# Filling products at eight more places in TensorE's order of stages

**Trace summary.** The page is one execution under the profiler, slowest core; times in us unless marked ns, Lnnn a source line. Parts: engine busy times, 40 slices in busy tenths (PEclk is TensorE's granted clock), DMA queues, the critical chain, the costliest instruction groups (busy, mean ns, idle before and its releaser), DMA issues.

```text
span 339.5 us, 5358 instructions
## 1 busy us (share of the span) xinstructions
PE 299.6 (88%) x1786; PEld 194.3 (57%) x1786; DVE 213.9 (63%) x817; ACT 156.0 (46%) x365; POOL 111.4 (33%) x133
## 2 busy tenths in 40 slices
PE   8978778787797999659899999988999999998994
PEld 5865445453654785327585557534655675655661
DVE  0165365897989758999653596799724853845222
ACT  2522336214125302322548663385887224669671
POOL 2151102341764513344412022553420331462222
PEclk9999788979979589996959999999999999999999
DMA  8970000000300000000000000000000000000000
GB/s 261 385 282 4 0 0 0 2 1 2 90 1 3 1 2 0 1 0 2 1 0 3 0 0 2 0 3 0 22 2 1 1 2 22 2 0 0 24 1 24
DMA packets 3404, 9.72 MB, mean 29 GB/s; under 512 B 600, under 2 KB 2108, under 8 KB 3120
## 3 DMA queue, kind: packets, MB, share of 16 engines
q1 hardware_dynamic: 2800, 8.61, 7.2%
q10 hardware_dynamic: 576, 0.77, 0.8%
HBM read 8.63 MB, written 0.74 MB: 28 GB/s over the span
## 4 chain that ended last, share of the span: by engine, by line
PE 54%; DVE 27%; issue 9%; POOL 6%; ACT 3%; POOLq 0%; DVEq 0%; ACTq 0%
PE PS L713 10%; PE PS L730 8%; PE PS L445 5%; PE PS L421 4%; POOL roots L1337 4%; PE PS L628 3%; DVE stats L948 3%; PE PS L615 3%; PE PS L458 2%; PE PS L691 2%; PE PS L508 2%; PE PS L427 2%; DVE probs L1095 2%; PE PS L518 2%; DVE u L1164 2%
## 5 line engine op out<-in xcount | busy, mean ns | idle before, releaser
L909 ACT ACTIVATE hid_room<-PS,b1f 128x363 f32<-128x363 f32 x128 | 62.7, 566 | 40.4 <-PE PS L713 27.0
L1337 POOL TENSOR_TENSOR roots<-roots,mhalf 121x6 f32<-121x6 f32 x24 | 35.0, 1458 | 86.4 <-DVE roots L963 61.2
L713 PE MATMUL PS<-x5T,w1s 128*128 128x364 f32 x256 | 56.1, 355 | 2.3 <-ACT hid_room L909 1.6
L713 PEld LDWEIGHTS PS<-x5T,w1s 128*128 128x128 f32 x256 | 41.7, 193 | 18.6 <-issue 9.1
L1433 POOL TENSOR_TENSOR pack<-pack 128x363 f32<-128x363 f32 x28 | 23.6, 844 | 68.8 <-DVE pack L1285 68.8
L730 PE MATMUL PS<-hid_room,pack 128*64 128x363 f32 x256 | 45.3, 478 | 0.0
L1285 DVE SCALAR_TENSOR_TENSOR pack<-PS,pack,gate_room 128x363 f32<-128x363 f32 x32 | 19.0, 592 | 32.9 <-PE PS L730 29.6
L730 PEld LDWEIGHTS PS<-hid_room,pack 128*64 128x64 f32 x256 | 16.3, 136 | 17.9 <-issue 13.7
L445 PE MATMUL PS<-xT,pack 128*64 128x182 f32 x180 | 18.8, 373 | 3.1 <-DVE res L1106 3.1
L445 PEld LDWEIGHTS PS<-xT,pack 128*64 128x64 f32 x180 | 14.8, 159 | 7.3 <-DVE res L1106 3.7
L615 PE MATMUL PS<-u 128*121 128x363 f32 (+2 forms) x72 | 15.9, 372 | 0.3 <-DVE u L1164 0.2
(11 more groups left out here) (242 smaller groups left out, 564.6 us busy)
## 6 DMA issues: line engine op xcount, KB each, us to landing
pack<-in_pack SPq DMA_DIRECT2D x1, 2036.0 KB, 13.4
pack<-in_pack SPq DMA_DIRECT2D x1, 1556.0 KB, 17.1
xnat<-in_x_nat SPq DMA_DIRECT2D x3, 336.0 KB
xT<-in_x_T SPq DMA_DIRECT2D x4, 189.0 KB, 5.8
pack<-in_pack SPq DMA_DIRECT2D x1, 703.0 KB, 9.0
out_dram<-outb SPq DMA_DIRECT2D x4, 168.0 KB
pack<-in_pack SPq DMA_DIRECT2D x1, 609.0 KB, 7.2
pack<-in_pack SPq DMA_DIRECT2D x2, 256.0 KB, 3.9
```

What stands on the lines that cost most here:

```text
L713: last = mm(PS[bank][:, 0:TW], w1s[:, part, e, 128 * c:128 * (c + 1)], x5T[pair % 2][:, h, :], start=(part == 0), stop=(part == 1))
L909: act(hid[:, e % 2, h, c, :], PS[UP_BANKS[HC * UNITS * pair + k]][:, 0:TT], ACT.Gelu, bias=b1f[:, HC * e + c:HC * e + c + 1]).then_inc(ac[ ...
L1337: P.tensor_tensor(s["rstd"][:, :], s["ve"][:, :], mhalf[0:TP, :], ALU.pow).then_inc(ln_rs[n], 1)
```

**Timings so far.**

| | before |
|---|---|
| median of 3 runs, us | 341.49 (340.99 to 343.25) |
| the profiled execution: time, us | 341.34 |
| its span, us | 339.5 |
| PE busy | 299.6 us, 88% |
| DVE busy | 213.9 us, 63% |
| ACT busy | 156.0 us, 46% |
| POOL busy | 111.4 us, 33% |
| chain that ended last, by engine | PE 54%, DVE 27%, issue 9%, POOL 6%, ACT 3% |
| mean granted clock of PE | 0.939 |

**Task.**

```python
h = L0_tok(x)                                # convolution, 15 taps, 128 -> 64, over the norm of its window
h = h + L0_attn(layernorm(h))                # masked attention, softmax over the queries
h = h + L0_ffn(layernorm(h))                 # the top half of the tokens by a router: gelu, 64 -> 256 -> 64
h = h + L1_attn(layernorm(h))                # recurrent x_state and rho, in closed form with decay matrices
h = h + L1_ffn(layernorm(h))                 # 8 experts, top 2 of a softmax, 64 -> 256 -> 64
```

**Patch.** Eight stages of filling products are entered in `ORDER`; nothing else of the order is moved. `S.k4` and `S.k5` stand ahead of A1.t1 and A0.norm1, `S.k9` and `S.k10` together between A1.router and A2.conv0a, `S.k11` between B0.denoms and B0.carry0, `B0.k6` (three products, which wait for the third `gd` of the pair) between B1.denoms and A2.sc1, `B0.k7` (eight products) directly ahead of B0.t5, and `B1.k5` directly ahead of B1.t5, with five products; the earlier `B0.k5` keeps three. That is 31 products in all. Those on bank 7 that stand behind A0.t1 also wait for `wqk_set`, since that bank holds `wqk` until ScalarE has copied it. The lines of `ORDER` behind these are only wrapped anew.

```diff
--- before.py
+++ after.py
@@ -77,28 +77,28 @@
 ORDER = """
     A0.sq S.band A0.conv0a A0.conv0b A0.conv1a A0.conv1b A0.win A0.combine S.k0 A1.sq A1.conv0a A0.norm0 A1.conv0b
     A0.t1 S.w0 A1.conv1a A0.proj A1.conv1b A0.sc0 A1.win A0.sc1 A0.sc2 A1.combine A1.norm0 S.b0 A1.k1 A0.exp S.k1
-    S.k2 A0.values S.k3 A1.t1 A1.proj A0.pv A1.sc0 A1.sc1 A1.sc2 A0.v A0.norm1 A1.exp A1.values A0.k2 S.k6 S.k7 S.k8
-    A2.sq A0.t2 A1.pv A0.router A1.v A1.norm1 A0.up0 A0.up1 S.b1 A0.ffn_down A1.k2 A0.rank A1.t2 S.b2 A0.fback
-    A1.router A2.conv0a A0.norm2 S.b3 A1.up0 B0.t3 A1.up1 A1.rank A1.ffn_down A1.fback A1.norm2 B0.dx0 B0.dx1
-    B0.usum S.w1 S.w2 A2.conv0b A2.conv1a A2.conv1b B0.denoms B0.carry0 B1.t3 A2.win B0.carry1 S.w3 A2.combine
-    B1.dx0 A2.norm0 B1.dx1 B0.gram0 S.w4 S.w5 B1.usum A2.t1 B0.gram1 A2.proj A2.sc0 B1.denoms A2.sc1 B1.carry0
-    B1.carry1 A2.sc2 S.w6 S.w7 B0.linear A3.sq B1.gram0 B0.norm4 B1.gram1 A2.exp A2.values B1.linear B0.t4 A2.pv
-    B0.dy0 B1.norm4 B0.dy1 A2.v B1.t4 B0.embed B1.dy0 A2.norm1 B0.eback B1.dy1 A2.k2 A2.t2 A2.router B0.norm5
-    B1.embed B1.eback B0.twice6 A2.up0 B0.x5 A2.up1 A2.rank B0.split B0.k5 A2.ffn_down A2.fback B0.t5 B0.logits
-    A3.conv0a B1.norm5 B1.twice6 B0.ex B0.gate B1.x5 B1.split A3.conv0b A3.conv1a A2.norm2 B0.gT A3.conv1b B1.t5
-    B0.gA B1.logits B0.gB B0.gC B1.ex X0.0 B1.gate S.j1 A3.win A3.combine A3.norm0 X0.1 B1.gT S.j3 B1.gA X0.2 B1.gB
-    Y0.0 B1.gC X0.3 B2.t3 Z0.0 X0.4 B2.dx0 B2.dx1 X0.5 A3.t1 B2.usum Y0.1 A3.proj X0.6 A3.sc0 X0.7 Z0.1 B2.denoms
...
+    S.k2 A0.values S.k3 S.k4 A1.t1 A1.proj A0.pv A1.sc0 A1.sc1 A1.sc2 A0.v S.k5 A0.norm1 A1.exp A1.values A0.k2 S.k6
+    S.k7 S.k8 A2.sq A0.t2 A1.pv A0.router A1.v A1.norm1 A0.up0 A0.up1 S.b1 A0.ffn_down A1.k2 A0.rank A1.t2 S.b2
+    A0.fback A1.router S.k9 S.k10 A2.conv0a A0.norm2 S.b3 A1.up0 B0.t3 A1.up1 A1.rank A1.ffn_down A1.fback A1.norm2
+    B0.dx0 B0.dx1 B0.usum S.w1 S.w2 A2.conv0b A2.conv1a A2.conv1b B0.denoms S.k11 B0.carry0 B1.t3 A2.win B0.carry1
+    S.w3 A2.combine B1.dx0 A2.norm0 B1.dx1 B0.gram0 S.w4 S.w5 B1.usum A2.t1 B0.gram1 A2.proj A2.sc0 B1.denoms B0.k6
+    A2.sc1 B1.carry0 B1.carry1 A2.sc2 S.w6 S.w7 B0.linear A3.sq B1.gram0 B0.norm4 B1.gram1 A2.exp A2.values
+    B1.linear B0.t4 A2.pv B0.dy0 B1.norm4 B0.dy1 A2.v B1.t4 B0.embed B1.dy0 A2.norm1 B0.eback B1.dy1 A2.k2 A2.t2
+    A2.router B0.norm5 B1.embed B1.eback B0.twice6 A2.up0 B0.x5 A2.up1 A2.rank B0.split B0.k5 A2.ffn_down A2.fback
+    B0.k7 B0.t5 B0.logits A3.conv0a B1.norm5 B1.twice6 B0.ex B0.gate B1.x5 B1.split A3.conv0b A3.conv1a A2.norm2
+    B0.gT A3.conv1b B1.k5 B1.t5 B0.gA B1.logits B0.gB B0.gC B1.ex X0.0 B1.gate S.j1 A3.win A3.combine A3.norm0 X0.1
+    B1.gT S.j3 B1.gA X0.2 B1.gB Y0.0 B1.gC X0.3 B2.t3 Z0.0 X0.4 B2.dx0 B2.dx1 X0.5 A3.t1 B2.usum Y0.1 A3.proj X0.6
+    A3.sc0 X0.7 Z0.1 B2.denoms X0.8 A3.sc1 B2.carry0 Y0.2 A3.sc2 A3.exp B2.carry1 B2.gram0 B2.gram1 A3.values Z0.2
...
@@ -400,7 +400,15 @@
 
             def fill_t5(pair):
                 te.wait_ge(ln_xc[5], pair + 1)
-                fill(b_bank(pair)[1], 3)
+                fill(b_bank(pair)[1], 5 if pair == 1 else 3)
+
+            def fill_t5_long(pair):
+                te.wait_ge(ln_xc[5], pair + 1)
+                fill(b_bank(pair)[1], 8)
+
+            def fill_linear(pair):
+                te.wait_ge(ve_s["gd"], 2 * G * pair + 3)
+                fill(b_bank(pair)[2], 3)
 
             def transposes(dst, src, done):
 
@@ -738,7 +746,8 @@
 
             stages = {"A.win": win, "A.conv0a": partial(conv_even_and_odd, 0), "A.conv0b": partial(conv_even_and_odd, 1),
                       "A.conv1a": partial(conv_sum, 0), "A.conv1b": partial(conv_sum, 1), "A.combine": combine, "A.t1": t1, "A.k1": fill_t1,
-                      "A.k2": fill_t2, "A.k3": fill_t3, "B.k4": fill_t4, "B.k5": fill_t5,
+                      "A.k2": fill_t2, "A.k3": fill_t3, "B.k4": fill_t4, "B.k5": fill_t5, "B.k6": fill_linear,
+                      "B.k7": fill_t5_long,
                       "A.proj": proj, "A.sc0": partial(scores, 0), "A.sc1": partial(scores, 1), "A.sc2": partial(scores, 2),
                       "A.v": values, "A.pv": pv, "A.t2": t2, "A.router": router, "A.up0": partial(ffn_up, 0),
                       "A.up1": partial(ffn_up, 1), "A.ffn_down": ffn_down, "A.fback": fback, "B.t3": t3,
@@ -771,6 +780,8 @@
                 if part[0] == "k":
                     if part == "k0":
                         te.wait_ge(band_set, 1)
+                    if ORDER.index("S." + part) > ORDER.index("A0.t1"):
+                        te.wait_ge(wqk_set, 1)
                     fill(PS[7], 3)
                 if part[0] == "j":
                     fill(PS[6], 3)
```

More of the change, by code:

```diff
@@ L89 @@
-    B0.gA B1.logits B0.gB B0.gC B1.ex X0.0 B1.gate S.j1 A3.win A3.combine A3.norm0 X0.1 B1.gT S.j3 B1.gA X0.2 B1.gB
-    Y0.0 B1.gC X0.3 B2.t3 Z0.0 X0.4 B2.dx0 B2.dx1 X0.5 A3.t1 B2.usum Y0.1 A3.proj X0.6 A3.sc0 X0.7 Z0.1 B2.denoms
-    X0.8 A3.sc1 B2.carry0 Y0.2 A3.sc2 A3.exp B2.carry1 B2.gram0 B2.gram1 A3.values Z0.2 B2.linear B2.norm4 A3.pv
-    X0.9 A3.v B2.t4 Y0.3 B2.dy0 B2.dy1 Z0.3 X0.10 A3.norm1 B2.embed Z0.4 Y0.4 B2.eback A3.t2 X0.11 A3.router
-    B2.norm5 X0.12 A3.up0 Y0.5 Z0.5 A3.up1 A3.rank B2.twice6 B2.x5 X0.13 Z0.6 A3.ffn_down X0.14 A3.fback B2.split
@@ L94 @@
[L94 to L98, removed]
@@ L99 @@
-    B3.t5 Y2.5 B3.logits Z2.6 X2.14 X2.15 Y2.6 B3.ex B3.gate Z2.7 X3.0 X3.1 Y2.7 X3.2 B3.gT X3.3 B3.gA XF2 B3.gB
-    Y3.0 Z3.0 B3.gC X3.4 Z3.1 Z3.2 X3.5 Z3.3 X3.6 Z3.4 Y3.1 Y3.2 Z3.5 X3.7 X3.8 X3.9 X3.10 X3.11 Y3.3 Y3.4 X3.12
-    Z3.6 X3.13 Y3.5 Z3.7 X3.14 X3.15 Y3.6 Y3.7 XF3
+    S.k2 A0.values S.k3 S.k4 A1.t1 A1.proj A0.pv A1.sc0 A1.sc1 A1.sc2 A0.v S.k5 A0.norm1 A1.exp A1.values A0.k2 S.k6
+    S.k7 S.k8 A2.sq A0.t2 A1.pv A0.router A1.v A1.norm1 A0.up0 A0.up1 S.b1 A0.ffn_down A1.k2 A0.rank A1.t2 S.b2
@@ new lines @@
+    B2.linear B2.norm4 A3.pv X0.9 A3.v B2.t4 Y0.3 B2.dy0 B2.dy1 Z0.3 X0.10 A3.norm1 B2.embed Z0.4 Y0.4 B2.eback
+    A3.t2 X0.11 A3.router B2.norm5 X0.12 A3.up0 Y0.5 Z0.5 A3.up1 A3.rank B2.twice6 B2.x5 X0.13 Z0.6 A3.ffn_down
+    X0.14 A3.fback B2.split Y0.6 X0.15 Z0.7 A3.norm2 X1.0 Y0.7 X1.1 B2.t5 X1.2 XF0 B2.logits X1.3 Y1.0 B2.ex X1.4
+    X1.5 Y1.1 X1.6 X1.7 Z1.0 B2.gate B2.gT Y1.2 B2.gA B2.gB X1.8 B2.gC Y1.3 B3.t3 X1.9 B3.dx0 Z1.1 B3.dx1 Z1.2 X1.10
+    Z1.3 B3.usum Z1.4 Y1.4 X1.11 X1.12 X1.13 X1.14 B3.denoms X1.15 B3.carry0 Y1.5 Z1.5 B3.carry1 B3.gram0 B3.gram1
@@ new lines @@
+    B3.linear Y1.6 Z1.6 B3.norm4 Z1.7 X2.0 X2.1 Y1.7 B3.t4 X2.2 X2.3 B3.dy0 B3.dy1 XF1 Z2.0 Z2.1 X2.4 X2.5 Y2.0
+    B3.embed Y2.1 B3.eback X2.6 X2.7 Z2.2 B3.norm5 Z2.3 B3.twice6 Y2.2 X2.8 X2.9 Y2.3 X2.10 X2.11 B3.x5 B3.split
+    Z2.4 Z2.5 X2.12 Y2.4 X2.13 B3.t5 Y2.5 B3.logits Z2.6 X2.14 X2.15 Y2.6 B3.ex B3.gate Z2.7 X3.0 X3.1 Y2.7 X3.2
+    B3.gT X3.3 B3.gA XF2 B3.gB Y3.0 Z3.0 B3.gC X3.4 Z3.1 Z3.2 X3.5 Z3.3 X3.6 Z3.4 Y3.1 Y3.2 Z3.5 X3.7 X3.8 X3.9
+    X3.10 X3.11 Y3.3 Y3.4 X3.12 Z3.6 X3.13 Y3.5 Z3.7 X3.14 X3.15 Y3.6 Y3.7 XF3
```

**Estimate beforehand.** It took a chain of waits between PE and DVE to bound 40 to 180 us, and PE the experts behind; 341.5 - 6.1 + 1.4 = 336.8 us, predicted as 336.5 us, from 329.5 to 343.0.

**Effect.** The kernel now needs 2.0% more time.

The kernel took 349.38 us (median of 4 runs, 346.33 to 350.81) against 341.58 us before (4 runs, 340.99 to 343.25): a ratio of 1.0197, 95% interval 1.013 to 1.0264. In a later comparison the same kernel took 335.36, 345.58, 346.31 and 350.98 us. So seven of its eight times lie between 345.6 and 351.0 us and one at 335.4 us, while all 30 times of the kernel before lie between 340.9 and 343.7 us.

What follows compares the result with a forecast made beforehand.

Steps and rivals of the forecast that it cites:

- Each stretch at half clock on the chain is worth up to half its length, if fills hold the clock.: Between 40 and 180 us: 30.6 us at half clock, so at most 15.3 us won from the four stretches.
- The fills in waits cost nothing.: Most fills lie in waits and are free; the eight ahead of the first t5 cut its 3.33 us wait to about 1.2.
- Five products ahead of the second t5 lie on the path and cost 1.4 us.: Ahead of the second t5 PE comes without a wait, so five products at 0.27 us each add 1.4 us.
- 40% of the half clock in the four stretches (65 to 75, 105 to 125, 145 to 165 and 165 to 180 us) is won, 6.1 us.: Four stretches within 65 to 180 us: 6.1 us of at most 15.3 won, the rest lost to DVE and remaining gaps.
- The way to the slower side: Clock falls later in busy PE stretches, 15 fills on the path cost 4 us: 345.5 us; chance 0.17 for slower by over 1%.
- each stretch at half clock follow a time in which PE stood still: Between 40 and 180 us: half-clock stretches follow PE standing still, the clearest a 3.33 us wait ahead of the first pair's t5.

**Why the prediction was wrong.**

**The main cause.** The changed kernel is slower, 349.38 against 341.58 us by the medians of four runs, because TensorE runs at half clock (1.2 instead of 2.4 GHz) for longer where the experts' products begin, which is on the path. From the first expert product to the end the traced execution before the change took 169.4 us, and the traced ones of the change 173.8 and 172.7 us, with the same products in that part. The granted clock in the first 22 us of it was 0.80 before and 0.55 and 0.61 after: 2 x 0.20 x 22 = 8.8 us at half clock, against 19.8 and 17.2 us. In ten traces, this part took 166.3 us at 0.96, 168.6 at 0.84, 169.3 to 169.4 at 0.80, 172.7 at 0.61 and 173.8 to 174.1 at 0.54 or 0.55: some 0.4 us for each us at half clock. The longer stretch makes up 4.4 us of the 6.8 us that the profiled span grew. With six more filling products, in the two short waits ahead of the first expert product (0.32 and 0.76 us), the long stretch was gone in the one trace taken: 166.3 us for that part, and four times of 337.9 to 340.1 us (median 339.55), a ratio to the kernel before of 0.9907 (0.9876 to 0.9939). The other 2.4 us of the change's span came ahead of that part: 1.35 us won by the gates' transposes, 3.8 us lost between these and the first expert product.

**What the prediction said, step by step.**

- *Each stretch at half clock on the chain is worth up to half its length, if fills hold the clock.* This failed first, for 145 to 165 us (6.8 us at half clock). The eight products ahead of the first pair's t5 did hold the clock there in the profiled execution, and won nothing: the transposes of the gates start 11.56 or 11.57 us behind t5 in nine of ten traces (in the tenth, twelve more products delayed them), whether the convolution between ran at full clock or half. They wait for DVE: from the start of its last step for the experts' input to the start of its last step for the gates it takes 11.91 us, waiting for no other engine, before and after. The chain of waits before showed it: the convolution's 6.78 us stood on it (L445), but a wait of 0.70 us stood right behind, ahead of the gates' transposes (L681), so PE had been ready first:

```profile
154.77 6.78 PE PS L445 x53
...
162.78 0.70 issue
163.48 0.47 PE PS L681 x3
```

- *The fills in waits cost nothing.* This failed in the same place. The eight themselves fit into their wait (1.64 us, with 1.71 us of waiting left). But a convolution that ends sooner leaves PE idle for 3.37 us ahead of the gates; behind this wait the clock fell, and from the gates' transposes to the first expert product it took 10.4 us, against 6.65 us before. With the eight alone it was 10.2 us; without them, in the change, 7.8 us, and the kernel took 343.17 us (ratio 0.9978, 0.9941 to 1.0015). In these traces the half clock was moved from a place where DVE hid it to one where nothing does.
- *Five products ahead of the second t5 lie on the path and cost 1.4 us.* This held: from the gates' transposes to the first expert product 7.8 us with them against 6.5 us without, both at full clock for most of it, is 1.3 us; in the profiled execution of the change, at half clock, they took 2.17 us.
- *40% of the half clock in the four stretches (65 to 75, 105 to 125, 145 to 165 and 165 to 180 us) is won, 6.1 us.* By the first t5 the profiled execution was 1.4 us ahead, and by the gates' transposes 1.35 us; nothing more was won. The first two stretches did run at full clock, but a new one at half clock came between them, which the prediction had no term for: from 74 to 92 us the granted clock was 0.62, against 1.00 before, and the transposes that follow it (for B0.denoms) started at 93.89 us instead of 89.69 us. Five traces with the six earlier stages of fills have this stretch (0.62 or 0.63) and reach the first t5 at 150.3 to 151.5 us; the two others with these fills have 1.00 there and reach it at 147.3 and 148.6 us, against 151.92 us before. Even this gain isn't the early fills' for certain. With only the eight products added to the kernel before, and so with the products up to them those of the kernel before, the first t5 started at 148.97 us, in an execution without half clock from 105 to 125 us.
- *The way to the slower side: the clock falls a few us later in busy stretches, and half of the fills lie on the path, 345.5 us.* Its first half is what happened, at a price of 4.4 us from the first expert product on. Its second half is shown for the five. Nine more of the 31 stand on the chain of waits of the changed kernel with 0.1 us of waiting or less behind them, and what they cost wasn't measured by a run. Three of these, ahead of A1.t1, ran at half clock together with the twelve fills ahead of them: the fifteen took 5.55 us, and A1.t1 started at 39.02 us without a wait, where the kernel before had started it at 37.97 us behind a wait of 1.43 us for DVE.

**What is shown and what stays open.** Shown is that in ten traces the time from the first expert product on follows the half clock at its start, and that the kernel with six more products there was faster in all four runs than seven of the change's eight. Not shown is why the clock falls there and why it stays down for 9 us in some executions and 20 us in others. The prediction had each stretch at half clock follow a time in which PE stood still; the two short waits aren't needed for this one: with both filled the clock still fell near 170 us, with PE busy throughout, and was back by 174 us. Nor is the long wait ahead of the gates needed for the long stretch: without the five products and with only the six earlier stages of fills that wait was 0.31 and 0.54 us, and the clock 0.54 and 0.55. So the long stretch isn't of one fill: it stood in the traces with the six earlier stages alone, with the eight alone and without the five, in kernels whose times spread over 9 to 16 us (337.3 to 347.3, 337.9 to 346.5 and 334.8 to 350.8 us). The kernel before shows no such spread in time: 30 times lie within 2.9 us, and two traces are alike within 0.12 us. But its executions aren't alike in the clock either. Both traces are of executions at a mean of 0.939, while 26 others had 0.910 to 0.940, which by its two levels is some 41 to 61 us at half clock (an estimate from these means and a span of 340 us). Where it lay in those isn't traced; it cost little. The Trainium skill's page "TensorE: Matmul & The Clock Gate", section "What's actually happening", says that the number of matmuls at the low level at a kernel's start differs from run to run. The traces show such a difference later in the kernel too, with the first t5 3 us apart behind the same products. How often each of these kernels draws the long stretch would need more executions than there were.

**What to carry to other kernels.**

A stretch at half clock is worth something only if no other engine ends later at the next meeting point: look for the wait right behind it, however short, before counting its half. A fill that makes PE faster ahead of such a point moves the idle time to it, and the clock may then fall where nothing hides it; so try first the waits ahead of the longest PE-bound stretch, here 1.1 us ahead of the experts, where six products gave the lowest median of all the kernels, 339.55 us. And where the clock differs from execution to execution, one trace and four times are a thin base for a median: list every time.

**What the runs showed of the hardware.**

TensorE stayed at half clock while it was busy: from 180 to 190 us the changed kernel shows PE busy 10.00 of 10.00 us at a granted clock of 0.50, about 20 us in all from 172 to 192 us, behind waits of only 0.32 and 0.76 us. And it fell without any wait: with these two filled, PE was busy from 164 to 174 us without a break (transposes, products over 32 rows, products 16 columns wide and fills), and the granted clock went from 1.00 at 169 us to 0.50 at 170 to 173 us and back to 1.00 by 174 us. The granted clock isn't a property of the program alone: the changed kernel took 335.4 us at a mean granted clock of 0.973 and 351.0 us at 0.926. Nor does the mean clock alone give the time: the kernel before took 340.9 us at 0.919 and 343.7 us at 0.930.
